# One table of PSUM banks, merged rotary products and moves, and a new hand order in a six-layer windowed-attention kernel

## Chip, cores and metric

The kernel runs on one core of one Trainium2 chip. The metric is the device time of one execution in microseconds (us).

## What is computed

The input is 16 sequences of 256 tokens and 128 features. A first adaLN block (a linear-attention form) is followed by the part that takes nearly all the time: six layers, each of windowed attention and a feed-forward network, applied to each sequence. Cut to what matters:

```
for i in range(6):
    x = attn_layer(shift_tokens(x), Wqkv[i], q_scale[i], k_scale[i], Wo[i]) + x
    x = ffn_layer(shift_tokens(x), ln_g[i], ln_b[i], W1[i], b1[i], W2[i], b2[i]) + x

attn_layer: q, k, v = 16 heads of 64 features; q, k = l2norm(.) * scale
            q, k = q*cos*s + rotate_half(q)*sin*s, the same for k with 1/s
            softmax of 8*q.k over windows of 32 queries by 64 keys, masked; times v; times Wo
ffn_layer:  (x - mean)/sqrt(var + 1e-5)*g + b, W1 to a and gate, a*gelu(gate), W2, + b2
```

## The kernel before

Each of the 6 x 16 = 96 pairs of layer and sequence ("batch" in the code) goes through one software pipeline. A **period** issues, on every engine, one fixed list of steps (`PE_ORDER`, `DVE_ORDER`, `ACT_ORDER`, `POOL_ORDER`, `SP_ORDER`, lines 51 to 68), and `walk` (line 365) repeats it 98 times. A step belongs to one of three stages: the next batch (projection, norms, rotary, move), the current one (scores, softmax, values), or the last one (output projection, feed-forward). There is no planner at run time: the order was written out by hand, and each engine is strictly in order, so a step that waits holds all behind it. All x stay in SBUF, features on partitions, tokens on columns.

The steps, with the line of their code:

- **XS** (DVE, 995): shifts x into `xs`. **PA/PB 0..3** (PE, 1296): projection of keys (0, 1) and queries (2, 3), first and second half of the head features, one full bank of 512 columns each. **RA/RB** (DVE, 1009): products of a bank with the rotary tables, two instructions of 512 columns a bank. **QA/QB** (ACT, 748): squares of the same bank; it is free when both have read it. **AD** (POOL, 625): adds two products, of 1024 columns. With `AD3` the last query half is there.
- **NK/NQ, CK/CQ, TK/TQ, RTK/RTQ** (PE 1307, DVE 1038, PE 1316, ACT 759 and 764): norms of keys and queries. **RK, TU, UC, KN, KM** (POOL, PE, DVE 1018, PE 1332, DVE 1025): the key's norm turned, spread over its rows and multiplied into `ks`, two instructions of 512 columns for each of two banks.
- **MK, MQ** (SP, `move`, line 499): moves `ks` to `kt` and `qs` to `qt`, 1 MB each, to the layout of the scores. Each is 8 DMAs of 32 partitions. MQ waits for `AD3`, MK for both KM; SP's list has MQ ahead of MK.
- **S0, S1** (PE, 1351 and 1359): a mask and 128 small matmuls of scores for each half of the sequence, into two banks `score_ps` that both halves use in turn. **M** (DVE, 1043 and 1048): row maxima. **E** (ACT, 792): exponentials, 16 a half in four parts of four, each with its sum. **AR, AN, DT** (DVE 1070, POOL 607, DVE 1056): reciprocals, scaling, transpose.
- **XT, XC** (PE 1341, DVE 1031): x turned, then copied to SBUF as values. **PV** (PE, 1373): attention times x, four banks a half; **OC** (ACT 774, DVE 1063): eight copies of these banks to `att_t`.
- **WO 0..3** (PE, 1386): output projection in four parts. **XA** (DVE, 1086 and 1087): its result plus x, shifted. **XB** (DVE, 1092): its result plus x, kept as `x1`. **CEN, SQ, VAR, LN, XG** (PE 1405, ACT 800, PE 1408, ACT 805 and 809, DVE 1097): normalisation. **UP, G, H** (PE 1418, ACT 816, DVE 1104): W1, gelu, product. **DN, X** (PE 1425, DVE 1111): W2, and the new x from it, a bias and `x1`. **LG, LE** (ACT, 767 and 769): loads of the activation tables for gelu and for exp and ln.
- **MW, MC** (PE 1237, ACT 732): a quarter of the next layer's folded weights and its copy, in 4 periods of 16 in the first five layers. **BI** (PE 1399): bias products, once a layer.

PSUM has 8 banks: two are `score_ps`, one is `small_ps` (norms), and five are shared by the table `BANK_OF` (line 69). `users_before` (375) and `bank_free` (1254) find for each step which step used its bank last, and make PE wait until that has been read.

Of the kernel before, what the change touches and what calls it, by code (L numbers as in the profile page):

```python
# [13 lines left out]
P = 128  # L14
# [17 lines left out]
MOVES = 8  # L32
# [19 lines left out]
S0 PB0 PA0 PB1 WO0 PA1 WO1 PA2 PB2 PA3 NK S1 TK WO2 PB3 BI WO3 TU XT CEN KN1 VAR NQ KN0 UP0 UP1 TQ UP2 PV0 DN PV1  # L52
# [17 lines left out]
PB0:3 PA0:4 PB1:2 WO0:0 PA1:1 PA2:3 PB2:2 PA3:4 PB3:2 TU:1 XT:3 CEN:4 KN1:0 KN0:1 UP0:3 UP1:0 UP2:2 PV0:4,0,3,1  # L70
DN:2 PV1:1,0,3,4 BI:4 MW:3,4
# [63 lines left out]
BANKS = 5  # L135
HALF_BANK = ("WO", "CEN", "DN", "TU", "BI", "MW")


def build(nc, t):

    with ExitStack() as ctx:
# [7 lines left out]
        score_ps = [ctx.enter_context(nc.psum_tensor(f"score_ps{e}", [P, 512], F32)) for e in range(2)]  # L149
        bank_ps = [ctx.enter_context(nc.psum_tensor(f"bank_ps{i}", [P, 512], F32)) for i in range(BANKS)]  # L150
        ring_ps, out_ps = bank_ps[0:3], bank_ps[3:5]
        small_ps = ctx.enter_context(nc.psum_tensor("small_ps", [P, 512], F32))
        norm2_ps = small_ps[:, 0:TOKENS]
        norm2_t_ps = small_ps[:, TOKENS:2 * TOKENS]
# [49 lines left out]
        neg_max = sb("neg_max", [P, HEADS])  # L204
# [7 lines left out]
        x1 = sb("x1", [P, TOKENS])  # L212
# [17 lines left out]
        def carve(parts, *shape):  # L230
# [196 lines left out]

        var_ps = bank_ps[BANK_OF["CEN",][0]][:, TOKENS:2 * TOKENS]
# [19 lines left out]
        def _(sp):  # L448
# [183 lines left out]
        def _(act):  # L632
# [108 lines left out]
            def step(s, g, b, parity, layer):  # L741
# [8 lines left out]
                if kind in ("RTK", "RTQ"):  # L750
# [5 lines left out]
                    else:  # L756
# [3 lines left out]
                                         norm2_t_ps.rearrange("p (t u m) -> p t u m", t=TILES, u=QUADS)[:, :, :, 0:4],  # L760
# [68 lines left out]
        def _(dve):  # L829
            start_with_credit(dve, x2_ready, o_dve, turn_ready, xs_ready, prod_ready, clamped, rkt_ready, kn_ready,  # L830
                              max_ready, nb_ready, inv_ready, b1_added, x1_ready, xs1_ready, xg_ready,
# [157 lines left out]
            def step(s, g, b, parity, layer):  # L989
# [9 lines left out]
                if kind in ("RA", "RB"):  # L999
# [19 lines left out]
                if kind == "KM":  # L1019
# [13 lines left out]
                if kind in ("CK", "CQ"):  # L1033
# [55 lines left out]
                if kind == "XB":  # L1089
# [419 lines left out]
```

## Time and profile before

| | |
|---|---|
| three runs | 3557.83, 3560.40, 3561.59 us; median 3560.4 us |
| the profiled execution | 3550.04 us |
| its span, first to last instruction | 3548.2 us |
| busy: PE / PE weight loads / DVE / ACT / POOL | 90% / 63% / 72% / 75% / 41% |
| mean granted TensorE clock | 0.991 |

The span is what the rows below measure. Busy shares say how full each engine is; of PE they are an upper estimate, since matmuls overlap and their ends are modelled. The chain that ended last tells what the end of the kernel hung on, step by step.

### The profile page before, as it was taken

Reading aid. Unit: us, or ns where it says so; the run is one execution under the profiler, and the core shown is the slowest. Engines: PE = TensorE matmul, PEld = TensorE weight load, DVE = VectorE, ACT = ScalarE, POOL = GpSimd, SP = SyncE. Lnnn points to the kernel's source line nnn. Section 1 sums busy time; section 2 is a strip of 40 time slices with the busy share of each in tenths; the row PEclk is TensorE's granted clock in tenths of the full one; section 3 lists DMA queues with packets and bytes.
Section 4 is the critical chain, followed back from the end, with each engine's and each line's share of the span. In section 5 each row is a group of like instructions: output and inputs, shape, how many; then the busy total and the mean of one; then the engine's idle time right before and its main releaser. Section 6 shows DMA issues by size and latency. Waiting matters only on the chain.

```text
span 3548.2 us, 108211 instructions
## 1 busy us (share of the span) xinstructions
PE 3190.6 (90%) x41340; PEld 2236.6 (63%) x41532; DVE 2549.7 (72%) x5331; ACT 2659.3 (75%) x8985; POOL 1446.0 (41%) x1276
## 2 busy tenths in 40 slices
PE   6779998999999999999999999999999999999997
PEld 4446666666666666666666666666666666666664
DVE  5667776777777777777777777777777677777774
ACT  5657777877777777777778777777877777777875
POOL 2234343543434354343444344443434354343441
PEclk9989999999999999999999999999999999999998
DMA  2032322223232222323232332223232232323221
GB/s 71 1 73 50 91 57 65 74 60 73 67 73 52 70 74 60 84 56 73 49 85 55 73 80 54 69 65 73 52 88 60 62 76 59 73 49 73 56 66 49
DMA packets 249016, 229.76 MB, mean 65 GB/s; under 512 B 26995, under 2 KB 246662, under 8 KB 247734
## 3 DMA queue, kind: packets, MB, share of 16 engines
q1 hardware_dynamic: 248502, 222.83, 26.1%
q8 instruction: 332, 5.44, 0.6%
q14 instruction: 182, 1.49, 0.1%
HBM read 19.30 MB, written 2.10 MB: 6 GB/s over the span
## 4 chain that ended last, share of the span: by engine, by line
PE 55%; SPq 17%; issue 7%; DMA 5%; ACT 4%; POOL 4%; DVE 3%; DVEq 0%; ACTq 0%
PE bank_ps L1296 19%; SPq L503 17%; PE bank_ps L1386 15%; PE score_ps L1359 8%; DMA kt<-ks 5%; PE bank_ps L1373 4%; POOL qs L625 4%; PE small_ps L1307 3%; ACT probs L792 2%; PE bank_ps L1425 2%; PE score_ps L1351 1%; DVE prod L1009 1%; PE small_ps L1316 1%; PE bank_ps L1408 1%; PE bank_ps L1405 1%
## 5 line engine op out<-in xcount | busy, mean ns | idle before, releaser
L792 ACT ACTIVATE probs<-score_ps,neg_max,rq 128x64 f32<-128x64 f32 x3072 | 1206.8, 426 | 290.1 <-DVE neg_max L1048 290.1
L1009 DVE TENSOR_TENSOR prod<-bank_ps,tables 128x512 f32<-128x512 f32 x1536 | 948.7, 679 | 293.2 <-PE bank_ps L1296 285.3
L625 POOL TENSOR_TENSOR ks<-prod 128x1024 f32<-128x1024 f32 x192 | 455.2, 2371 | 1243.3 <-DVE prod L1009 1243.3
L1296 PE MATMUL bank_ps<-xs,wqk 128*128 128x256 f32 x3072 | 738.2, 383 | 9.6 <-issue 5.3
L1386 PE MATMUL bank_ps<-att_t,fold 128*128 128x256 f32 x3072 | 729.0, 380 | 2.0 <-ACT att_t L774 1.7
L792 ACT ACTIVATION_READ_ACCUMULATOR probs<-score_ps,neg_max,rq 128x1 f32 x3072 | 694.8, 226 | 0.0
L1296 PEld LDWEIGHTS bank_ps<-xs,wqk 128*128 128x128 f32 x3072 | 575.9, 190 | 96.3 <-issue 7.7
L1386 PEld LDWEIGHTS bank_ps<-att_t,fold 128*128 128x128 f32 x3072 | 577.4, 191 | 78.0 <-ACT att_t L774 2.5
L748 ACT ACTIVATE square<-bank_ps,biases 128x512 f32<-128x512 f32 x768 | 504.2, 704 | 75.9 <-PE small_ps L1307 63.0
L607 POOL TENSOR_TENSOR probs<-probs,inv_sums 128x512 f32<-128x512 f32 x384 | 397.1, 1045 | 385.4 <-DVE inv_sums L1070 385.4
L625 POOL TENSOR_TENSOR qs<-prod 128x1024 f32<-128x1024 f32 x192 | 453.8, 2363 | 205.6 <-DVE prod L1009 205.6
L774 ACT ACTIVATE att_t<-bank_ps 128x512 f32<-128x512 f32 x480 | 255.5, 596 | 287.9 <-PE bank_ps L1373 287.9
L1373 PE MATMUL bank_ps<-turned,x 32*128 32x512 f32 x3072 | 385.6, 614 | 77.9 <-DVE hidden L1104 64.6
L1043 DVE TENSOR_REDUCE row_max<-score_ps 128x8 f32<-128x512 f32 x384 | 247.2, 686 | 200.3 <-PE score_ps L1359 195.8
L1359 PEld LDWEIGHTS score_ps<-kt,qt 64*32 64x32 f32 x24576 | 255.1, 105 | 154.4 <-DMA kt<-ks 95.8
L1359 PE MATMUL score_ps<-kt,qt 64*32 64x64 f32 x24576 | 287.4, 226 | 66.9 <-DMA kt<-ks 61.9
L1063 DVE COPY att_t<-bank_ps 128x512 f32<-128x512 f32 x288 | 190.0, 688 | 200.3 <-PE bank_ps L1373 200.3
L1418 PE MATMUL bank_ps<-xg,w 128*128 128x256 f32 (+1 forms) x1152 | 293.4, 392 | 31.5 <-DVE xg L1097 31.5
L1373 PEld LDWEIGHTS bank_ps<-turned,x 32*128 32x128 f32 x3072 | 155.8, 184 | 229.5 <-issue 229.5
L1056 DVE STREAM_TRANSPOSE turned<-probs 128x512 f32<-128x512 f32 x384 | 269.7, 703 | 7.1 <-POOL probs L607 2.9
L1418 PEld LDWEIGHTS bank_ps<-xg,w 128*128 128x128 f32 (+1 forms) x1152 | 195.6, 180 | 86.8 <-DVE xg L1097 58.4
L1025 DVE TENSOR_TENSOR ks<-ks,bank_ps 128x512 f32<-128x512 f32 x384 | 243.9, 675 | 3.3 <-PE bank_ps L1332 3.3
(181 smaller groups left out, 3180.6 us busy)
## 6 DMA issues: line engine op xcount, KB each, us to landing
qt<-qs SPq DMA_DIRECT2D x768, 128.0 KB, 2.5
kt<-ks SPq DMA_DIRECT2D x768, 128.0 KB, 2.5
wqk<-in_L_ffn_Wqkv SPq DMA_DIRECT2D x6, 1024.0 KB, 5.0
wv_turned<-in_wv_turned SPq DMA_DIRECT2D x6, 512.0 KB, 4.9
wo<-in_L_ffn_Wo SPq DMA_DIRECT2D x6, 512.0 KB, 5.9
out_dram<-ks SPq DMA_DIRECT2D x16, 128.0 KB, 1.9
w<-in_L_ffn_W SPq DMA_DIRECT2D x6, 341.0 KB
x_all<-in_L_attn_x SPq DMA_DIRECT2D x3, 512.0 KB, 6.0
```

What stands on the lines that cost most here:

```text
L503: sp.dma_start(dst.rearrange("p (u b) c -> p u b c", b=2)[row_:row_ + HALF, :, r // 2, :], src[HALF * r:HALF * (r + 1), a, :, :]).then_inc ...
L607: pool.tensor_tensor(probs[i][:, part, :, :].rearrange("p j e k -> p (j e) k"), probs[i][:, part, :, :].rearrange("p j e k -> p (j e) k"), ...
L625: pool.tensor_tensor(dst, prod_a[p % 2], prod_b[p % 2], ALU.add).then_inc(rot_ready, 1)
L748: nc.scalar.activation(square[p % COUPLES][a][:, :], bank_of(("PB" if a else "PA", p)), ACT.Square, bias=zero_col[:, :]).then_inc(sq_ready, 1)
L792: last = nc.scalar.activation(probs[i][:, j, e, :], score_ps[e][:, KEYS * j:KEYS * (j + 1)], ACT.Exp, bias=neg_max[:, h:h + 1], scale=rq[p ...
L1009: last = V.tensor_tensor((prod_b if a else prod_a)[p % 2][:, f, :] .rearrange("p (u c) -> p u c", u=2), bank.rearrange("p (u c) -> p u c", ...
L1056: V.transpose(turned[:, i, 8 * c:8 * c + 8, :].rearrange("p h k -> p (h k)"), probs[i][:, 4 * c:4 * c + 4, :, :].rearrange("p j e k -> p ( ...
L1296: last = mm(bank_of(s)[:, TOKENS * f:TOKENS * (f + 1)], wqk[:, n, 2 * c + f, a, :], xs[:, WINDOW:PADDED], start=True, stop=True)
L1359: last = mm(score_ps[e][WINDOW * w:WINDOW * (w + 1), KEYS * j:KEYS * (j + 1)], qt[64 * e:64 * e + 64, j, q0:q0 + WINDOW], kt[64 * e:64 * e ...
L1373: last = mm(bank_of(s, w), x2[rows, parity, k, i, :], turned[rows, i, :, WINDOW * k:WINDOW * (k + 1)], start=(k == 0), stop=(k == 1))
L1386: last = mm(bank_of(("WO", 0)), fold[layer % 2][:, h, :], att_t[:, h, :], start=(h == 0), stop=(h == HEADS - 1))
L1418: last = mm(bank_of(s)[0:size, TOKENS * n:TOKENS * (n + 1)], w1[layer % 2][:, col:col + size], xg[:, :], start=True, stop=True)
```

## The change

`score_ps` and `small_ps` are dropped as separate users: all 8 banks are in `BANK_OF`, the scores of each half have two banks of their own, the norms of keys and of queries have one bank each that others use too, and `bank_free` waits for their readers (the exponentials, the logarithm of the norm). WO and DN use one bank: DN adds its products onto those of WO (`start=False`), so that XB and `x1` go away and X reads that one bank. The two products of RA/RB become one instruction of 1024 columns, and so do the two of KM. A move is 4 DMAs of 64 partitions, the two head halves interleaved row by row. XC goes from DVE to ACT, as does one OC (six on ACT and two on DVE, from five and three). All lists and the table are new:

```diff
-MOVES = 8
+MOVES = 4
 PE_ORDER = """
-S0 PB0 PA0 PB1 WO0 PA1 WO1 PA2 PB2 PA3 NK S1 TK WO2 PB3 BI WO3 TU XT CEN KN1 VAR NQ KN0 UP0 UP1 TQ UP2 PV0 DN PV1
+PB1 PA1 S1 S0 PB0 PA0 WO0 PA2 WO1 PB2 NK WO2 PA3 TK BI WO3 PB3 CEN TU XT VAR KN1 NQ KN0 UP0 UP1 UP2 TQ PV1 DN PV0
 MW
 DVE_ORDER = """
-XS M0 RA0 RB0 RB1 AR00 RA1 RA2 RB2 RA3 CK DT00 M1 RB3 BI XA XB AR10 AR01 UC XC KM1 XG KM0 CQ DT01 AR11 H0 H1 DT11
-DT10 H2 OC00 OC03 X OC12
+XS RB1 RA1 M1 RB0 RA0 M0 AR10 RA2 CK RB2 AR11 DT10 RA3 BI XA RB3 UC DT11 AR00 KM1 XG CQ KM0 DT00 H0 AR01 H2 H1 DT01
+OC13 OC12 X
 ACT_ORDER = """
-E00 E01 QA0 QB0 QB1 E02 QA1 E03 QA2 QB2 RTK QA3 E10 E11 E12 SQ QB3 LN E13 LG G0 G1 G2 LE OC02 OC01 RTQ OC11 OC13
-OC10 MC
+QA1 QB1 E10 E11 E12 QA0 QB0 E13 E00 E01 QA2 RTK E02 QA3 QB2 SQ QB3 LN E03 LG G0 XC G1 G2 LE RTQ OC10 OC00 OC03 OC02
+OC01 OC11 MC
 POOL_ORDER = """
-AD0 AN00 AD1 TB0 AD2 RK AD3 TB1 AN01 AN11 AN10
+AD0 AN10 AD1 TB0 AD2 RK AN11 AD3 TB1 AN00 AN01
 BANK_OF = """
-PB0:3 PA0:4 PB1:2 WO0:0 PA1:1 PA2:3 PB2:2 PA3:4 PB3:2 TU:1 XT:3 CEN:4 KN1:0 KN0:1 UP0:3 UP1:0 UP2:2 PV0:4,0,3,1
-DN:2 PV1:1,0,3,4 BI:4 MW:3,4
+PB1:6 PA1:3 S1:1,2 S0:5,0 PB0:6 PA0:4 WO0:7 PA2:3 PB2:4 NK:6 PA3:2 PB3:3 CEN:6 TU:2 XT:1 KN1:2 NQ:3 KN0:4 UP0:2
+UP1:0 UP2:4 PV1:1,5,6,2 PV0:2,4,0,1 BI:6 MW:6,3
@@ move
-                    for r in range(4):
-                        row_ = DIM_HEAD * (r % 2) + HALF * a
-                        sp.dma_start(dst.rearrange("p (u b) c -> p u b c", b=2)[row_:row_ + HALF, :, r // 2, :],
-                                     src[HALF * r:HALF * (r + 1), a, :, :]).then_inc(done, 16)
+                    for half in range(2):
+                        sp.dma_start(dst.rearrange("p (u b) c -> p u b c", b=2)[a::2, :, half, :],
+                                     src[64 * half:64 * half + 64, a, :, :]).then_inc(done, 16)
@@ RA, RB
-                    for f in range(2):
-                        last = V.tensor_tensor((prod_b if a else prod_a)[p % 2][:, f, :]
...
+                    V.tensor_tensor((prod_b if a else prod_a)[p % 2].rearrange("p f (u c) -> p f u c", u=2),
+                                    bank.rearrange("p (o u c) -> p o u c", o=1, u=2).to_broadcast([P, 2, 2, TOKENS]),
+                                    tables[:, n, a, :, :].rearrange("p f (o c) -> p f o c", o=1)
+                                    .to_broadcast([P, 2, 2, TOKENS]), ALU.mult).then_inc(prod_ready, 1)
@@ KM
+                    k_ = ks[:, :, 2 * c:2 * c + 2, :].rearrange("p a u c -> p a (u c)")
+                    V.tensor_tensor(k_, k_, twice(bank_of(("KN", c))), ALU.mult).then_inc(kn_ready, 1)
@@ M
-                    V.scalar_tensor_tensor(out=neg_max[:, :], in0=row_max[:, :, :].rearrange("p j e -> p (j e)"),
+                    V.scalar_tensor_tensor(out=neg_max[:, i, :], in0=row_max[:, :, :].rearrange("p j e -> p (j e)"),
@@ bank_free
+                    if u[0] in ("NK", "NQ"):
+                        pe.wait_ge(logs_ready, at(gu, 2, int(u[0] == "NQ") + 1))
+                    if u[0] == "S":
+                        pe.wait_ge(exp_ready, at(gu, TILES * PARTS, rank(ACT_ORDER, ("E", u[1], PARTS - 1), "E") + 1))
@@ DN
-                        last = mm(bank_of(s), w2[layer % 2][0:size, c, :], hidden[0:size, c, :], start=(c == 0),
-                                  stop=(c == FCHUNKS - 1))
+                        last = mm(bank_of(("WO", 0)), w2[layer % 2][0:size, c, :], hidden[0:size, c, :], start=False,
+                                  stop=(c == FCHUNKS - 1), skip_group_check=True)
```

The way the norms are computed is unchanged.

## Rows read from the trace of the kernel before

**Rows 1.** The profile's page: busy time by engine, and the chain by engine.

```profile
PE 3190.6 (90%) x41340; PEld 2236.6 (63%) x41532; DVE 2549.7 (72%) x5331; ACT 2659.3 (75%) x8985; POOL 1446.0 (41%) x1276
PE 55%; SPq 17%; issue 7%; DMA 5%; ACT 4%; POOL 4%; DVE 3%; DVEq 0%; ACTq 0%
```

**Rows 2.** Line 995 (XS, once a period): durations, first and last start.

```profile
L995 DVE TENSOR_SCALAR xs<-x_all x96: 273/275/286, 162.9 to 3446.8; 64x256 f32<-64x256 f32 x96
```

**Rows 3.** Busy time in a stretch: span, PE, PEld, DVE, ACT, POOL, clock, DMA share, GB/s.

```profile
720.00:1270.00 550.00, 504.76 (x6782) 355.10 (x6812) 404.45 (x813) 422.87 (x1424) 235.60 (x200) 1.00 0.28 68
```

**Rows 4.** The chain that ended last, 1734 to 1757 us: start, us, what.

```profile
1734.26 1.41 PE score_ps L1359 x91
1735.67 0.37 PE small_ps L1316 x2
1736.04 1.73 PE bank_ps L1386 x8
1737.77 0.88 PE bank_ps L1296 x4
1738.71 0.57 issue
1739.28 0.69 DVE prod L1009
...
1740.04 2.36 POOL qs L625
...
1742.49 0.59 SPq L503
...
1752.93 2.44 DMA kt<-ks
1755.41 1.48 PE score_ps L1359 x91
```

**Rows 5.** Busy time in three stretches of a move, columns as in rows 3.

```profile
1743.00:1744.00 1.00, 1.00 (x18) 0.42 (x16) 0.83 (x2) 0.76 (x3) 0.40 (x1) 1.00 0.20 50
1745.00:1748.00 3.00, 2.97 (x14) 2.15 (x14) 2.38 (x6) 2.97 (x9) 0.85 (x1) 1.00 0.84 199
1748.00:1753.00 5.00, 4.10 (x30) 2.31 (x34) 4.07 (x8) 3.35 (x7) 1.20 (x2) 1.00 0.83 194
```

**Rows 6.** PE's timeline, one period on: start, us, what, idle before.

```profile
1766.52 1.07 PE L1307 MATMUL small_ps<-square,head_ones 128*32 128x256 f32 x16
...
1782.53 2.00 PE L1373 MATMUL bank_ps<-turned,x 32*128 32x512 f32 x16 [0.69 <-DVE hidden L1104]
1784.46 1.56 PE L1425 MATMUL bank_ps<-hidden,w 128*128 128x256 f32 x6
...
1789.31 1.48 PE L1359 MATMUL score_ps<-kt,qt 64*32 64x64 f32 x128 [0.65 <-DMA kt<-ks]
```

**Rows 7.** ACT's timeline in that period: exponentials, squares, tables, gelu, copies.

```profile
1758.46 0.41 ACT L792 ACTIVATE probs<-score_ps,neg_max,rq 128x64 f32<-128x64 f32 x1 [2.44 <-DVE neg_max L1048]
...
1761.54 1.87 ACT L748 ACTIVATE square<-bank_ps,biases 128x512 f32<-128x512 f32 x3
...
1779.75 1.28 ACT L767 ACT_TABLE_LOAD   x1
1781.05 1.30 ACT L816 ACTIVATE gate<-bank_ps,b_full 128x256 f32<-128x256 f32 x3
...
1788.18 1.58 ACT L774 ACTIVATE att_t<-bank_ps 128x512 f32<-128x512 f32 x3 [1.98 <-PE bank_ps L1373]
```

**Rows 8.** Groups by line, DVE: busy us, mean ns | idle before.

```profile
L1009 DVE TENSOR_TENSOR prod<-bank_ps,tables 128x512 f32<-128x512 f32 x1536 | 948.7, 679 | 293.2 <-PE bank_ps L1296 285.3 <-issue 6.7 <-POOL ks L625 1.0
L1031 DVE COPY x<-bank_ps 128x512 f32<-128x512 f32 x96 | 64.6, 673 | 0.3 <-PE bank_ps L1341 0.3
L1092 DVE TENSOR_TENSOR x<-bank_ps,x_all 128x256 f32<-128x256 f32 x96 | 40.8, 425 | 3.0
```

**Rows 9.** Timeline, the folding of weights: two starts of MW on PE, one MC on ACT.

```profile
1648.85 0.72 PE L1237 MATMUL bank_ps<-wo,wv_turned 64*128 64x128 f32 x8 [1.29 <-ACT att_t L774]
1684.05 0.71 PE L1237 MATMUL bank_ps<-wo,wv_turned 64*128 64x128 f32 x8 [1.29 <-ACT att_t L774]
...
1721.12 0.66 ACT L732 ACTIVATE fold<-bank_ps 128x256 f32<-128x256 f32 x2 [0.41 <-PE bank_ps L1237]
```

**Rows 10.** Line 1359 (scores): what PE sat idle for before it, us and times.

```profile
  DMA kt<-ks: 157.7, 130
```

More of the change, by code:

```diff
@@ L132, in copies @@
     return [x for x in order if x[0] == "OC"]
-BANKS = 5
-HALF_BANK = ("WO", "CEN", "DN", "TU", "BI", "MW")
+BANKS = 8
+HALF_BANK = ("WO", "CEN", "TU", "BI", "MW")
 def build(nc, t):
@@ L146, in sem @@
             return ctx.enter_context(nc.semaphore(name))
-        score_ps = [ctx.enter_context(nc.psum_tensor(f"score_ps{e}", [P, 512], F32)) for e in range(2)]
         bank_ps = [ctx.enter_context(nc.psum_tensor(f"bank_ps{i}", [P, 512], F32)) for i in range(BANKS)]
[L151 to L154, printed above, removed]
+        ring_ps, out_ps, score_ps, small_ps = bank_ps[0:3], bank_ps[3:5], bank_ps[5:7], bank_ps[7]
         ident = sb("ident", [P, P])
@@ L426, in bank_of, with norm_banks @@
             return bank[:, 0:TOKENS] if s[0] in HALF_BANK else bank[:, :]
+        def norm_banks(n):
+            bank = bank_of(("NQ",) if n else ("NK",))
+            return bank[:, 0:TOKENS], bank[:, TOKENS:2 * TOKENS]
         var_ps = bank_ps[BANK_OF["CEN",][0]][:, TOKENS:2 * TOKENS]
@@ L769, in step @@
                     nc.scalar.preload_act_table_set(LN_EXP_SET)
+                if kind == "XC":
+                    act.wait_ge(x_turned, at(g, 1, 1))
+                    if g >= 2:
+                        act.wait_ge(pv_ready, at(g - 1, TILES))
+                    nc.scalar.activation(x2[:, parity, :, :, :].rearrange("p k i c -> p (k i c)"), bank_of(("XT",)),
+                                         ACT.Copy).then_inc(x2_ready, 1)
                 if kind == "OC":
@@ L792, in step @@
                             last = nc.scalar.activation(
-                                probs[i][:, j, e, :], score_ps[e][:, KEYS * j:KEYS * (j + 1)], ACT.Exp,
-                                bias=neg_max[:, h:h + 1], scale=rq[parity][:, i, h:h + 1],
+                                probs[i][:, j, e, :], bank_of(("S", i), e)[:, KEYS * j:KEYS * (j + 1)], ACT.Exp,
+                                bias=neg_max[:, i, h:h + 1], scale=rq[parity][:, i, h:h + 1],
                                 accum_out=sums[i][:, h:h + 1])
@@ L1068, in step @@
                     part = slice(4 * c, 4 * c + 4)
-                    dve.wait_ge(exp_ready, at(g, TILES * PARTS, PARTS * i + 2 * (c + 1)))
+                    last_part = max(rank(ACT_ORDER, ("E", i, 2 * c + k), "E") for k in range(2))
+                    dve.wait_ge(exp_ready, at(g, TILES * PARTS, last_part + 1))
                     V.reciprocal(inv_sums[i][:, part, :].rearrange("p j e -> p (j e)"), sums[i][:, 8 * c:8 * c + 8]
@@ L1088, in step @@
                                     x_all[64:P, b * TOKENS:(b + 1) * TOKENS - 1], ALU.add).then_inc(xs1_ready, 1)
-                if kind == "XB":
-                    dve.wait_ge(wo_ready, at(g, 1, 1))
-                    dve.wait_ge(x_ready, at(g, 1))
-                    V.tensor_tensor(x1[:, :], bank_of(("WO", 0)), x_all[:, columns(b)], ALU.add
-                                    ).then_inc(x1_ready, 1)
                 if kind == "XG":
@@ L1109, in step @@
                     dve.wait_ge(xs1_ready, at(g, 1, 1))
-                    dve.wait_ge(x1_ready, at(g, 1, 1))
-                    V.scalar_tensor_tensor(out=x_all[:, columns(b)], in0=bank_of(("DN",)), scalar=vecs[layer % 2][:, 2:3],
-                                           in1=x1[:, :], op0=ALU.add, op1=ALU.add).then_inc(x_ready, 1)
+                    V.scalar_tensor_tensor(out=x_all[:, columns(b)], in0=bank_of(("WO", 0)), scalar=vecs[layer % 2][:, 2:3],
+                                           in1=x_all[:, columns(b)], op0=ALU.add, op1=ALU.add).then_inc(x_ready, 1)
             walk(DVE_ORDER, step)
@@ L1282, in _ @@
             first_proj = next(x for x in PE_ORDER if x[0] in ("PA", "PB"))
+            first_scores = next(x for x in PE_ORDER if x[0] == "S")
+            first_up = next(x for x in PE_ORDER if x[0] == "UP")
             first_kn = next(x for x in PE_ORDER if x[0] == "KN")
@@ L1358, in step @@
                                 q0 = P * i + WINDOW * w
-                                last = mm(score_ps[e][WINDOW * w:WINDOW * (w + 1), KEYS * j:KEYS * (j + 1)],
+                                last = mm(bank_of(s, e)[WINDOW * w:WINDOW * (w + 1), KEYS * j:KEYS * (j + 1)],
                                           qt[64 * e:64 * e + 64, j, q0:q0 + WINDOW],
```

63 lines of the change are left out of this document (26 added, 37 removed).

## The prediction

> **What bounds the kernel now.** I read the page first [rows 1]: no engine but PE is near full, and PE's 90% is an upper estimate. The chain that ended last holds PE for 55% only; 17% is SP issuing DMAs and 5% a DMA landing. So something outside PE closes the loop. The length of a period comes from the shift step, which runs 96 times [rows 2]: (3446.8 - 162.9) / 95 = 34.57 us. In a steady stretch [rows 3] PE is busy 504.76 of 550 us, that is 31.7 of 34.57, at a clock of 1.00; a fourth of the periods also fold weights (0.7 us), so bare PE work is about 31.5 and a period has some 2.9 us without. That is the ceiling of any new order: 95 x 2.9 = 275 us.
>
> The chain in order of time [rows 4] shows the loop. Scores at 1734.26, PE work to 1738.7, the last query products, POOL's last addition (2.36) to 1742.40, SP issuing 16 DMAs from 1742.49, the last at 1752.93, which lands 2.44 later, at 1755.37; scores 0.04 later. From the first issue to the landing of the keys: L = 12.9 us. PE's wait for that landing is 157.7 us in all [rows 10], 1.6 a period, and 0.65 in the period of [rows 6], which lasts 1789.31 - 1755.41 = 33.9. The old order has the move so close to the bound that S1, WO2 and PB3 stand before it and the next scores right behind.
>
> **The change, part by part.** *Order.* I walk one period of the new lists with durations of the old rows; 0 is the end of PV0, where PB1 starts. PE pieces: a projection bank 0.87 (0.88 with x4), a WO part 1.73, TK 0.37, one S 1.41 and about 0.45 for its two masks [rows 4], NK 1.0, PV 1.95, DN 1.5 (from start to next start) [rows 6].
> PE up to PB3's end: 8 banks 6.9, two S 3.7, four WO 6.9, NK and TK 1.4, together 18.9. None of these waits in the walk: the bank of PB1, which PB0 takes again, is read by ACT at 4.9, and PB0 comes at 5.4; PB3 waits for QA2, ready at 16.6. DVE stands free for RB3 (XA ends at 19.0), so RB3 20.2, AD3 22.65. The move starts at T = 22.65.
> ACT: S1 ends at 3.6, M1 (two maxima and the negation) takes 1.6, so the first exponential is at 5.25. From there to the last gelu ACT has 8 parts of exponentials at 1.54 (eight instructions take 3.08 [rows 7]) = 12.3, six squares at 0.62 = 3.7, the key's norm 0.65, SQ 0.45, LN 1.0, a table load 1.28, three gelus 1.3, the moved XC 0.6: 21.3, and 0.6 of waits (CEN, VAR), so 27.2. Then H2 and H1 on DVE to 28.2, DN (behind PV1, 26.5 to 28.4) to 29.9, PV0 to 31.95. PE's own work ends there too: 31.5 plus a wait of 0.5 for XG. **The walk gives 32.0.**
> *Moves.* The next keys are needed at 32.0 + 1.73 (PB1, PA1) + 0.45 = 34.15, so L may be 34.15 - 22.65 = 11.5 before PE waits. What is L with 8 DMAs of 256 KB in place of 16 of 128? Upper end 12.9, nothing gained: the DMA engines are already 83 to 84% busy at 194 to 199 GB/s [rows 5], and the bytes (2.1 MB) are the same. Lower end: the gaps go and the rate is that of a full share, 199 / 0.84 = 237 GB/s, so 8.9 us, plus 1.0 before bytes flow (50 GB/s at 1743 us) [rows 5] and 0.4 to the end: 10.3. Nothing excludes worse either, as half the writes now go to every second row. I take the middle, 11.6: SP issues half as often, but the data does not shrink. Cost on the path about 0.1.
> This is where the Trainium skill speaks against the change. SBUF — State Buffer, section on the DMA port swizzle, says that rows 0 to 63 reach no more ports than rows 0 to 31, so a transfer of 64 rows is no faster than one of 32; each new move still reads from 64 adjacent rows. By that rule L stays near the 12.9 of the trace and the time is that of the second rival; the 199 GB/s of [rows 5] fit it as well as they fit the pace of issue.
> *Products.* 8 pairs of 0.679 + 0.61 become one of 1024 columns. Bounds: no gain (1.29), or one fixed part less (1.18). The same for KM. I take 1.2; on the path it is 0.1, in RB3. With XB (0.425) and XC (0.673) gone too [rows 8], DVE drops by about 3 us a period, and was not the bound: worth nothing by itself, its cover is PE's 31.5.
> *XC and one OC on ACT:* 0.6 + 0.53 more. XC lies in the chain of ACT above, so it is in the 32.0; the six OC run behind PV1 and PV0, ahead of QA1, which waits for RA1 till 3.5 anyway.
> *Residual in PSUM, own score banks:* no PE work. S0 can follow S1 at once, and the bank of the scores is held longer: UP1 waits for E03 (24.0) and comes at 24.5, so it is free by half a microsecond.
> *Folding.* New wait: MW writes banks 6 and 3, and the very next steps PB1 and PA1 want them. PB1 waits for MC, which on ACT stands behind five OC (2.65) after PV0; then 0.66 [rows 9]: PB1 starts at 3.4 instead of 0, with all of PE queued behind it. 20 periods x 3.4 = 68 us. Before, these periods are 35.2 apart [rows 9], up to 36.3, some 1.6 over the others, of which the waiting DMA hid part. BI now costs its 2 us in full: 6 x 2 = 12.
>
> **Sum.** Before: 20 folding periods at 35.8 and 75 at (3284 - 716) / 75 = 34.24. That is 0.35 above the period of [rows 6]; such scatter I add to the walk too. After: 95 x (32.0 + 0.1 + 0.35) = 3083, plus 68 and 12 = 3163, against 3284. Gain 121; start and end I leave unchanged. In the profiled execution, 3550.04 us (span 3548.2), that makes 3429; the median of the runs is 10 higher, 3560.4, so **3440 us**.
>
> **Rivals.**
> *The moves keep their time* (L = 12.9, the port rule). From the scores (2.15) to the move (22.65) are 20.5 us, so the loop is 20.5 + 12.9 = 33.4 a period, 1.3 above the 32.1 taken, in the 75 periods without folding: + 97, so 3537. For: DMA share 0.83 and equal bytes. Against: gaps in that share, and SP's 0.6 for each issue. Chance 0.14.
> *ScalarE becomes the bound.* In the walk ACT has 0.6 us of slack in 22 us, and everything (M1, exponentials, gelu, DN, PV0) hangs on it in one chain. If waits of 0.7 appear that the walk does not see: 95 x 0.7 = 67, so 3507. For: 422.87 busy of 550 [rows 3] and 1.1 us more. Against: nothing in the rows shows such a wait now. Chance 0.20.
> *All hidden:* L near 10.3, scatter and waits at half, period 31.7 + 0.2: 95 x 0.55 = 52 less and folding partly covered, 5: 3383. Chance 0.10.
> *Slower: the merged moves are slower than the old ones.* Writes to every second row at a lower rate, L above 13.3 decides (20.5 + 13.3 + 0.35 + a folding share of 0.45 = 34.6, the old mean). At L = 14.2, a rate near 170 GB/s: period 34.7 + 0.35, folding then costs 3.4 - 2.7: 95 x 35.05 + 14 + 12 = 3356, + 72, so 3632. For: no row shows such a pattern. Against: the runs stay 1 KB on both sides, as before. Chance 0.08.
> *Forecast:* chance 0.48, its own range 3405 to 3480.
>
> **Numbers.** 3440. The range reaches to most of the all-hidden case and of the moves that keep their time: 3390 to 3540; outside lie half of the first, a third of the second and the slower one. A measurement tells 0.2%, 7 us, from no change. Faster: forecast, ACT, all hidden, nearly all of the kept moves, 0.88; within 0.2% 0.03; slower 0.09.
>
> **What would show it.** Right: starts of XS 33.0 to 33.6 apart on average; PE's wait for the landed keys well under 1.6 a period; PE busy near 95% of a steady stretch; MW periods 3 us longer than the others, with PB1 waiting for MC (line 732). The 8 DMAs at a share over 0.84. Wrong: SP's issues of 0.6 grown to 1.2, or a landing 13 us after the first issue (kept or slower moves); PE waiting for DVE's `hidden` or ACT's gelu for more than 0.7 a period (ScalarE); the product of 1024 columns well over 1.3 us.

## The result, and the profile after

The changed kernel takes 3635.2 us (median of 4 runs, 3632.3 to 3644.6) against 3561.0 (3557.8 to 3561.6): ratio 1.0215, 95% interval 1.0194 to 1.0236. It is 2.1% slower. I had forecast 3440, and gave slower a chance of 9%, by another mechanism. The profiled execution took 3632.3 us, its span is 3630.5.

The page (busy time by engine, the granted clock in 40 slices, the chain by engine; the answer to [rows 1]):

```profile
PE 3234.1 (89%) x41340; PEld 2265.5 (62%) x41532; DVE 2446.7 (67%) x4083; ACT 2756.6 (76%) x9177; POOL 1443.1 (40%) x1276
PEclk9889999999999999999999999999999999999999
PE 56%; SPq 10%; DMA 9%; issue 8%; POOL 6%; DVE 4%; ACT 2%; DVEq 0%; ACTq 0%; POOLq 0%
```

DVE lost 103 us of busy time, where about 3 us a period (285 us) were forecast; where the rest went stands in the section on the hardware. SP's issuing fell from 17% of the chain to 10%. PE, which was to be near 95% busy in a steady stretch, is busy for 498.20 of the 550 us of the stretch of [rows 3], 91%; before it was 92%. XS now starts from 163.9 to 3531.0, so a period is (3531.0 - 163.9) / 95 = 35.44 us, where before it was 34.57 [rows 2] and 33.3 was forecast.

PE's groups by line (out<-in, shapes, count | busy us, mean ns | idle before them and what ended it), the first two of the kernel before, the last two of the changed one:

```profile
L1296 PE MATMUL bank_ps<-xs,wqk 128*128 128x256 f32 x3072 | 738.2, 383 | 9.6 <-issue 5.3 <-ACT square L748 3.2 <-ACT fold L732 0.8
L1359 PE MATMUL score_ps<-kt,qt 64*32 64x64 f32 x24576 | 287.4, 226 | 66.9 <-DMA kt<-ks 61.9 <-issue 4.9
L1298 PE MATMUL bank_ps<-xs,wqk 128*128 128x256 f32 x3072 | 808.9, 398 | 65.8 <-ACT fold L731 54.2 <-ACT square L747 6.5 <-issue 3.9
L1360 PE MATMUL bank_ps<-kt,qt 64*32 64x64 f32 x24576 | 312.5, 228 | 172.6 <-issue 131.6 <-DMA kt<-ks 39.7
```

Line 1360 (1359 before) holds the score matmuls. Before, they waited 61.9 us for the keys and 4.9 on "issue", which is idle time in which the engine waited for nothing that the profile shows. Now the keys cost 39.7 and issue 131.6. Line 1298 (projections, 1296 before) shows two more things: 54.2 us of the new wait for the fold, of the kind that was forecast (68 us with all that hangs on it), and a mean of 398 ns where the old kernel had 383.

PE's timeline, the scores of six periods in a row (start, us, what, idle before). S1 is one row of 128 (shown once), S0 is cut in two by a stall:

```profile
1985.76 1.48 PE L1360 MATMUL bank_ps<-kt,qt 64*32 64x64 f32 x128
1987.71 0.44 PE L1360 MATMUL bank_ps<-kt,qt 64*32 64x64 f32 x29
...
2022.18 1.32 PE L1360 MATMUL bank_ps<-kt,qt 64*32 64x64 f32 x109
2024.66 0.41 PE L1360 MATMUL bank_ps<-kt,qt 64*32 64x64 f32 x19 [1.17 <-issue]
...
2055.56 0.82 PE L1360 MATMUL bank_ps<-kt,qt 64*32 64x64 f32 x60
2057.25 0.88 PE L1360 MATMUL bank_ps<-kt,qt 64*32 64x64 f32 x68 [0.86 <-issue]
...
2089.59 0.33 PE L1360 MATMUL bank_ps<-kt,qt 64*32 64x64 f32 x12
...
2124.08 1.12 PE L1360 MATMUL bank_ps<-kt,qt 64*32 64x64 f32 x91
2127.02 0.63 PE L1360 MATMUL bank_ps<-kt,qt 64*32 64x64 f32 x37 [1.81 <-issue]
2127.57 3.17 PE L1298 MATMUL bank_ps<-xs,wqk 128*128 128x256 f32 x8
2130.53 2.45 PE L1387 MATMUL bank_ps<-att_t,fold 128*128 128x256 f32 x8
...
2160.42 0.67 PE L1360 MATMUL bank_ps<-kt,qt 64*32 64x64 f32 x43
2162.49 1.07 PE L1360 MATMUL bank_ps<-kt,qt 64*32 64x64 f32 x85 [1.40 <-issue]
```

The stall has a place. S0's matmuls done before it are 29, 109, 60, 12, 91 and 43: each time 48 or 49 fewer than the period before, counted round a circle of 128 (29 - 48 + 128 = 109). One matmul comes with one weight load, so the circle is 256 instructions. The stall sits at a boundary that returns every 256 instructions of PE's program. Of the 97 stalls of more than 0.5 us in the whole kernel 90, one in each of 90 periods, lie in the second of the two score steps, and 7 in the first.

The stall is also not the whole of it. The two rows behind the stall at 2127.02 are 8 matmuls each; behind the stalls of 1989, 2057 and 2162 us, at full clock, the same two take 1.99 and 1.89 us, here 3.17 and 2.45. The windows around them, and two windows of the next move (us, PE, PEld, DVE, ACT, POOL, clock, DMA share, GB/s):

```profile
2122.00:2124.00 2.00, 1.71 (x129) 1.44 (x130) 0.35 (x1) 1.27 (x2) 0.00 (x0) 1.00 1.19 293
2124.00:2126.00 2.00, 1.20 (x92) 0.97 (x92) 1.12 (x3) 0.81 (x5) 0.00 (x0) 1.00 0.04 9
2126.00:2128.00 2.00, 0.98 (x39) 0.86 (x39) 0.00 (x0) 2.00 (x12) 0.00 (x0) 1.00 0.00 0
2128.00:2130.00 2.00, 2.00 (x7) 1.62 (x6) 0.93 (x1) 1.94 (x11) 0.00 (x0) 0.56 0.04 8
2130.00:2132.00 2.00, 2.00 (x7) 1.59 (x7) 1.52 (x3) 0.00 (x0) 0.00 (x0) 0.59 0.00 0
2132.00:2134.00 2.00, 2.00 (x11) 1.77 (x10) 1.97 (x4) 1.96 (x7) 1.92 (x1) 1.00 0.00 0
...
2152.00:2154.00 2.00, 2.00 (x14) 1.37 (x14) 1.79 (x4) 1.08 (x3) 0.00 (x0) 1.00 1.00 269
2154.00:2156.00 2.00, 2.00 (x18) 0.87 (x11) 0.66 (x3) 0.35 (x1) 0.00 (x0) 1.00 1.12 244
```

Here PE was idle for 1.24 us ahead of S1 (for the keys) and for 1.81 in S0; then the granted clock is 0.56 and 0.59 for 4 us, near the lower of its two levels (1.2 of 2.4 GHz), and back at 1.00. This period lies at a change of layer: the 293 GB/s of the first window are weights of the next layer, which SP issued from 2117.57 on; the keys had landed at 2122.09. The stall of 1.81 us is the longest of the six shown, and whether that traffic has a part in its length was not tried.

And the chain that ended last, the same period (start, us, what), shows why nothing covers the stall or the slow clock:

```profile
2122.13 1.48 PE bank_ps L1360 x91
...
2125.20 1.81 issue
2127.02 0.63 PE bank_ps L1360 x37
2127.64 3.10 PE bank_ps L1298 x8
2130.74 2.24 PE bank_ps L1387 x8
...
2142.64 0.43 DVE xs L1092
...
2143.11 1.23 DVE prod L1013
...
2144.40 2.38 POOL qs L624
...
2146.86 0.60 SPq L502
...
2153.80 4.63 DMA kt<-ks
2158.43 0.04 issue
2158.47 1.48 PE bank_ps L1360 x91
```

It runs from scores to scores: PE to the last projection, the last product, POOL's addition, SP, the landing. From scores to the first issue are 24.73 us where I had walked 20.5: 1.81 of stall, (3.17 - 1.99) + (2.45 - 1.89) = 1.74 of slow clock, 0.16 of issue ahead of S0's mask, and 0.5 left. From first issue to landing are 2158.43 - 2146.86 = 11.6, the middle that I took. Over all 96 periods the median is 11.5 us, and 13.1 in the kernel before.

### The profile page after: what moved, and what is told of

It is laid out like the page before. It is cut to its first block, busy times and chain, and to the rows that moved or that the text cites. A ratio compares the mean times of both kernels' runs of the same rounds, so it can differ in the third digit from the quotient of the medians.

```text
span 3630.5 us, 106382 instructions
## 1 busy us (share of the span) xinstructions
PE 3234.1 (89%) x41340; PEld 2265.5 (62%) x41532; DVE 2446.7 (67%) x4083; ACT 2756.6 (76%) x9177; POOL 1443.1 (40%) x1276
## 3 DMA queue, kind: packets, MB, share of 16 engines
q8 instruction: 331, 5.42, 0.6%
## 4 chain that ended last, share of the span: by engine, by line
PE 56%; SPq 10%; DMA 9%; issue 8%; POOL 6%; DVE 4%; ACT 2%; DVEq 0%; ACTq 0%; POOLq 0%
PE bank_ps L1387 19%; PE bank_ps L1298 15%; SPq L502 10%; DMA kt<-ks 9%; PE bank_ps L1360 8%; POOL qs L624 5%; PE bank_ps L1374 4%; PE bank_ps L1309 3%; PE bank_ps L1419 2%; DVE prod L1013 2%; PE bank_ps L1425 1%; PE bank_ps L1352 1%; DVE xs L1092 1%; ACT att_t L779 1%; PE bank_ps L1317 1%
## 5 line engine op out<-in xcount | busy, mean ns | idle before, releaser
L1013 DVE TENSOR_TENSOR prod<-bank_ps,tables 128x1024 f32<-128x1024 f32 x768 | 924.1, 1222 | 636.6 <-PE bank_ps L1298 611.5
L797 ACT ACTIVATE probs<-bank_ps,neg_max,rq 128x64 f32<-128x64 f32 x3072 | 1192.9, 416 | 123.0 <-DVE neg_max L1052 123.0
L1298 PE MATMUL bank_ps<-xs,wqk 128*128 128x256 f32 x3072 | 808.9, 398 | 65.8 <-ACT fold L731 54.2
L797 ACT ACTIVATION_READ_ACCUMULATOR probs<-bank_ps,neg_max,rq 128x1 f32 x3072 | 666.4, 217 | 0.0
L779 ACT ACTIVATE att_t<-bank_ps 128x512 f32<-128x512 f32 x576 | 301.1, 604 | 255.1 <-PE bank_ps L1374 255.1
L1360 PE MATMUL bank_ps<-kt,qt 64*32 64x64 f32 x24576 | 312.5, 228 | 172.6 <-issue 131.6
L1360 PEld LDWEIGHTS bank_ps<-kt,qt 64*32 64x32 f32 x24576 | 265.4, 107 | 275.5 <-issue 200.0
L1045 DVE TENSOR_REDUCE row_max<-bank_ps 128x8 f32<-128x512 f32 x384 | 246.5, 684 | 105.3 <-PE bank_ps L1360 105.3
L1027 DVE TENSOR_TENSOR ks<-ks,bank_ps 128x1024 f32<-128x1024 f32 x192 | 233.5, 1216 | 21.9 <-PE bank_ps L1333 21.8
L1309 PE MATMUL bank_ps<-square,head_ones 128*32 128x256 f32 x3072 | 207.3, 388 | 0.0
```

The costliest lines, as they stand in the source:

```text
L779: nc.scalar.activation(att_t[:, :, P * i + WINDOW * w:P * i + WINDOW * (w + 1)], bank_of(("PV", i), w).rearrange("p (h q) -> p h q", q=WIN ...
L797: last = nc.scalar.activation(probs[i][:, j, e, :], bank_of(("S", i), e)[:, KEYS * j:KEYS * (j + 1)], ACT.Exp, bias=neg_max[:, i, h:h + 1] ...
L1013: V.tensor_tensor((prod_b if a else prod_a)[p % 2].rearrange("p f (u c) -> p f u c", u=2), bank.rearrange("p (o u c) -> p o u c", o=1, u=2 ...
L1298: last = mm(bank_of(s)[:, TOKENS * f:TOKENS * (f + 1)], wqk[:, n, 2 * c + f, a, :], xs[:, WINDOW:PADDED], start=True, stop=True)
L1360: last = mm(bank_of(s, e)[WINDOW * w:WINDOW * (w + 1), KEYS * j:KEYS * (j + 1)], qt[64 * e:64 * e + 64, j, q0:q0 + WINDOW], kt[64 * e:64 * ...
```

## The experiments

Two theories stood at first. **A**: PE is not supplied with instructions fast enough when 512 short ones come in a row, so S0 right behind S1 stalls, and the clock falls behind the stall. **B**: the larger moves, still in flight or in the queues, hold PE up.

**e2, three steps (WO0, PB0, PA0) between S1 and S0:** S0 and WO0 change places. (The expectations of e6 and e1 speak of six steps; it is three.)

```
-PB1 PA1 S1 S0 PB0 PA0 WO0 PA2 WO1 PB2 NK WO2 ...
+PB1 PA1 S1 WO0 PB0 PA0 S0 PA2 WO1 PB2 NK WO2 ...
```

> PE's list starts PB1 PA1 S1 WO0 PB0 PA0 S0 in place of PB1 PA1 S1 S0 PB0 PA0 WO0: 3.5 us of long matmuls stand between the two runs of 128 short ones. Theory A (PE runs out of fetched instructions when two runs of 128 score matmuls and 128 weight loads stand back to back; TensorE's clock falls behind the stall): the waits for nothing visible on the score line fall from 131.6 us on PE to under 40, the busy time of the projection line falls from 809 towards the 738 of the kernel before, and the time falls by 120 to 200 us, to 3440 to 3515. Theory B (the fetch of instructions waits in the DMA engines behind the larger moves): the stall moves with S1, which still stands where the moves end, and the time stays within 30 us of 3635. Theory C (the waits are of the new order's dependences): no change or worse.

Measured 3492.9 us (3489.8 to 3496.5), ratio to before 0.9811 [0.9795, 0.9828]: 142 us less by letting two steps change places. Its score group:

```profile
L1360 PE MATMUL bank_ps<-kt,qt 64*32 64x64 f32 x24576 | 292.8, 228 | 48.9 <-DMA kt<-ks 30.6 <-issue 17.1
```

Issue falls from 131.6 to 17.1, that is by 114.5 us, with DMAs, banks and instructions as in the change. The mean granted clock rises from 0.980 to 0.984: (1 - clock) x span is 73 us in the change and 56 here, so some 17 us of the 142 are the clock. The last 11 are other waits of PE. Periods without folding now go down to 32.1 us, the 32.0 of the walk.

**e3, the change with the old 16 transfers a period.**

```
-                    for half in range(2):
-                        sp.dma_start(... [a::2, :, half, :], src[64 * half:64 * half + 64, a, :, :])
+                    for r in range(4):
+                        sp.dma_start(... [row_:row_ + HALF, :, r // 2, :], src[HALF * r:HALF * (r + 1), a, :, :])
```

> The changed kernel with its moves cut as before, 16 DMAs of 32 partitions. Theory A: the stall on the score line stays near 130 us, and the keys land later, so the time rises by 0 to 70 us (3635 to 3705). Theory B: the stall falls to the 60 us of before and the time falls by 50 us or more. If merging moves brought nothing at all: same time within 10 us.

Measured 3720.9 us (3715.9 to 3724.8), ratio 1.0447 [1.0432, 1.0463].

```profile
L1361 PE MATMUL bank_ps<-kt,qt 64*32 64x64 f32 x24576 | 324.9, 239 | 241.8 <-DMA kt<-ks 139.3 <-issue 102.2
```

The stall stays (102.2) with the old transfers, so B falls. It is smaller than the 131.6 that A named, and the time is 16 us above the range that was expected: PE waits 139.3 us for the keys. Merging the transfers is worth 86 us inside the change.

**e4, the kernel before with the new transfers alone** (the edit of e3 the other way round).

> The kernel before with one part of the change alone, the moves as 8 DMAs of 64 partitions. If the landing comes 1 to 2.5 us earlier, PE's wait for kt falls from 157.7 us to under 60 and the time falls by 60 to 130 us, to 3430 to 3500. Theory A: no new waits on the score line, 63.5 us as before. Theory B: those waits grow to over 150 us, and the gain is gone. If the port rule holds: 3560 within 10 us.

Measured 3493.8 us (3490.8 to 3495.4), ratio 0.981 [0.9795, 0.9824].

```profile
L1358 PE MATMUL score_ps<-kt,qt 64*32 64x64 f32 x24576 | 290.2, 226 | 13.2 <-issue 9.3 <-DMA kt<-ks 3.7
```

The wait for the keys falls from 61.9 to 3.7 us, and the time by 66 against the 3560.2 of the kernel before in that series. One part of the change alone gives as much as the change with its order mended (e2).

**e5, MW and MC one step earlier, the rest as changed.**

```
-...TQ PV1 DN PV0 / MW          ...RTQ OC10 OC00 OC03 OC02 OC01 OC11 MC
+...TQ PV1 DN MW PV0            ...RTQ OC10 MC OC00 OC03 OC02 OC01 OC11
```

> The changed kernel with the folding of weights one step earlier: PE ... PV1 DN MW PV0, and MC on ACT ahead of OC00, so that PB1 does not wait for MC. The 20 folding periods lose their 2.67 us of wait and about 1 us of slow clock behind it: 3635 less 50 to 75 us, 3560 to 3585. If the wait only moves to PV0 or to S1: within 15 us of 3635.

Measured 3576.1 us (3573.0 to 3584.2), ratio 1.0045 [1.0028, 1.0062]: 59 us less than the change. The wait for the fold is gone from line 1297 (1298 before the edit) and its mean is down to 390:

```profile
L1297 PE MATMUL bank_ps<-xs,wqk 128*128 128x256 f32 x3072 | 789.5, 390 | 14.0 <-ACT square L746 7.3 <-issue 4.7 <-DVE xs L1000 1.1
```

The stall is larger than in the change (PE waits 156.6 us on issue at the score matmuls), and yet the mean granted clock is higher, 0.986 against 0.980. So the slow clock of the change comes about as much from the wait for the fold as from the stall.

**e6, both edits of order.**

> The change as it was made, with two edits of order: S0 stands six steps behind S1 (as in e2_far_apart), and MW and MC stand one step earlier (as in e5_fold_early). If the two costs are separate, PE running dry in 256 short score matmuls in a row and PB1 waiting for the fold, their gains add: 3635 - 142 - 59 = 3434 us, PE's wait on issue at the score matmuls stays near 17 us in all, and no matmul of L1298's successor waits for the fold. If both edits only uncover the same loop (the moves, whose landing PE awaits for 30.6 us in all in e2_far_apart), the second is worth under 20 us and the time is 3475 or more, with the awaited time on kt<-ks above 50 us.

Measured 3423.1 us (3422.1 to 3427.0), ratio 0.9612 [0.9593, 0.9631]. The two costs are separate and the gains add: 3434 was the sum, 11 more came.

```profile
L1359 PE MATMUL bank_ps<-kt,qt 64*32 64x64 f32 x24576 | 292.0, 226 | 56.3 <-DMA kt<-ks 33.9 <-issue 20.9
```

**e7, e2 with S1's instructions twice in a row.** A rival to A was left: that something about S0 beside S1 stalls (its banks, its half of qt and kt).

```
+                    for again in range(2 if s == first_scores else 1):
                         for e in range(2): mm(... mask_bf ..., start=True, stop=False)
                         for j in range(PAIRS): ... mm(... qt ..., kt ...)
```

> e2_far_apart (3492.9 us), but the masks and the 128 matmuls of S1 are issued twice, one set behind the other, into the same two banks; the second set starts the sums afresh, so what is computed stays. Bare PE work of this: 1.41 + 0.45 = 1.86 us a period, 96 x 1.86 = 178 us. Theory A (any 256 short matmuls with their 256 weight loads in a row outrun the supply of instructions, and the clock falls behind the stall): PE's wait on issue at the score matmuls is back above 100 us in all where e2_far_apart has 17, and the time is some 140 us over the bare sum, 3760 to 3840. Rival B (what stalled was S0 beside S1: other banks, other columns of qt and kt, its place beside the products): the set added reads and writes what the first does, so there is no stall, issue stays under 30 us in all, and the time is 3650 to 3690.

Measured 3842.4 us (3838.9 to 3847.1), ratio 1.0788 [1.0766, 1.081]: 349 over e2, of which 178 are bare work. That is 2 us above what A gave (3760 to 3840), and far from what B gave. Its score group, and one period (S1, the copy, then the step that follows):

```profile
L1361 PE MATMUL bank_ps<-kt,qt 64*32 64x64 f32 x36864 | 461.7, 229 | 174.1 <-issue 141.4 <-DMA kt<-ks 31.2
```

```profile
1702.33 1.48 PE L1361 MATMUL bank_ps<-kt,qt 64*32 64x64 f32 x128 [1.02 <-DMA kt<-ks]
1703.74 0.60 PE L1353 MATMUL bank_ps<-mask_bf,ident_bf 128*128 128x512 bf16 x2
1704.28 1.19 PE L1361 MATMUL bank_ps<-kt,qt 64*32 64x64 f32 x98
1706.89 0.45 PE L1361 MATMUL bank_ps<-kt,qt 64*32 64x64 f32 x30 [1.43 <-issue]
1707.28 1.99 PE L1388 MATMUL bank_ps<-att_t,fold 128*128 128x256 f32 x8
```

The copy has S1's banks and operands and stalls all the same (141.4 us in all): of 106 stalls of more than 0.5 us at the score matmuls 87 lie in the copy. So it is the instructions in a row. In this period 1.99 us follow, the time at full clock: after 1.02 and 1.43 us idle the granted clock stayed at 1.00, after 1.24 and 1.81 above it fell.

**e1, one WO step (1.73 us) between the scores.** It is 8 matmuls with their 8 weight loads; the expectation, which says 4 matmuls and 8 instructions, counts half.

```
-PB1 PA1 S1 S0 PB0 PA0 WO0 PA2 WO1 PB2 NK WO2 ...
+PB1 PA1 S1 WO0 S0 PB0 PA0 PA2 WO1 PB2 NK WO2 ...
```

> The changed kernel with one step between the two scores in place of six: PB1 PA1 S1 WO0 S0 PB0 PA0 PA2 ... WO0 is 4 matmuls of some 0.43 us, 1.73 us of PE work for 8 instructions. Theory A in its simple form (the supply lags while 256 short instructions run and catches up while long ones do): 1.73 us is more than the stall of 1.0 to 1.5 us that it has to make up, so most of the gain of e2_far_apart is here already: PE's wait on issue at the score matmuls 17 to 50 us in all and 3495 to 3535 us. Rival (what counts is how many instructions come in a stretch of several us, whatever a short pause does): issue above 80 us in all, 3570 to 3635.

Measured 3573.5 us (3566.3 to 3581.6), ratio 1.003 [1.0021, 1.004]. The wait came out as A has it (issue 17.5, as in e2), the time did not: 81 us over e2, above the 3495 to 3535 expected. It lies in the range of the rival, whose sign (issue above 80 us) did not come.

```profile
L1360 PE MATMUL bank_ps<-kt,qt 64*32 64x64 f32 x24576 | 296.1, 227 | 76.0 <-DMA kt<-ks 57.9 <-issue 17.5
L1324 PE MATMUL bank_ps<-ident_bf,rk_bf 128*48 128x128 bf16 x192 | 28.7, 233 | 42.0 <-POOL rk_bf L600 41.9
L624 POOL TENSOR_TENSOR qs<-prod 128x1024 f32<-128x1024 f32 x192 | 453.7, 2363 | 12.2 <-DVE prod L1013 11.6 <-ACT rk L763 0.6
```

Here S0 still stands ahead of PB0 and PA0, so the first key products are late; POOL, which in e2 idles 138.2 us ahead of the query additions, idles 12.2 and sets the pace: PE waits 41.9 for the key norm from POOL (7.9 in e2), and 57.9 for the keys (30.6). The profiled executions of e1 and e2 are 88 us apart: 34 are the wait for the key norm, 27 the wait for the keys, and some 26 the clock (0.977 against 0.984). These are costs of e1's own order, which has PB0 behind both scores and WO0, and no part of what e2 gained over the change. Against the change, e1 loses the same 114 us of stall and gets 31 at the key norm, 18 at the keys and about 10 of clock back.

**e8, the products and the key scalings of 1024 columns alone, on the kernel before** (the cut shows the products).

```
-                    for f in range(2):
-                        last = V.tensor_tensor(prod[..., f, :], bank, tables[:, n, a, f:f + 1, :], ALU.mult)
+                    V.tensor_tensor(prod, bank (twice, stride 0), tables[:, n, a, :, :], ALU.mult)
```

> The kernel before with one part of the change alone: each rotary product in one instruction of 1024 columns, and the key scaling in one. DVE's share falls by about 0.9 us a period (8 x 0.09 of products, two key scalings), PE's work is as it was. Theory (DVE is off the path but for the last product before the move): 0 to 0.15 us a period, so 3546 to 3560 us. Rival (DVE's products set when the move starts, through the eight banks that they free for PE): more than 0.3 us a period, under 3530. Below nothing: if an instruction twice as long makes POOL's addition wait longer for its first half, up to 0.5 us a period slower, 3608.

Measured 3558.4 us (3551.6 to 3563.7), ratio 0.9986 [0.9975, 0.9998]: worth 1 to 9 us, inside the 3546 to 3560 expected for an engine that does not bound.

**e9, e6 with POOL's tables of the next layer behind the key norm.**

```
-AD0 AN10 AD1 TB0 AD2 RK AN11 AD3 TB1 AN00 AN01
+AD0 AN10 AD1 AD2 RK AN11 AD3 AN00 TB0 AN01 TB1
```

> e6_both with POOL's TB0 and TB1 (the tables of the next layer, made once a layer) behind RK, so that the key norms no longer wait behind them at a change of layer. Theory: the five changes of layer each lose the wait of some 3 us that PE has there at TU and PV, so 15 us less than e6_both, ratio of the two near 0.9956. Rival (PE's wait there only moves on to the landing of the keys or to the next products, which need the tables): within 5 us of e6_both.

Measured 3409.3 us (3405.6 to 3418.8) against 3422.1 to 3427.0 of e6, ratio to before 0.9568 [0.9545, 0.959]: 14 us, 15 expected. This is the fastest version here, 4.3% under the kernel before.

**e10, e6 with the old 16 transfers.**

> e6_both (3423.1 us) with the 16 moves of 128 KB a period of the kernel before in place of the 8 of 256 KB. Theory (the walk: scores at 2.15, move at 22.65, so the loop of a period is 20.5 + L; with L = 12.9 it is 33.4 before scatter, and the moves set the period where they are not merged): PE's wait for the landing of the keys goes from 33.9 to above 120 us in all and the time is 3423 + 95 x (0.9 to 1.4) = 3508 to 3556 us. Rival (the new order gives the move enough room whatever its pace, and the gain of 86 us of merging in e3_old_moves came from the stalls around it): under 3470.

Measured 3565.0 us (3553.3 to 3577.7), ratio 1.0014 [0.9996, 1.0032]; PE waits 172.2 us for the keys. The moves bind, by 9 us more than the upper end. Merged transfers are worth 142 us in the mended order, 86 in the changed one, 66 in the old.

## Why the prediction was wrong

**The step that failed** is in the part on the residual and the score banks: "S0 can follow S1 at once". I priced two S as 2 x (1.41 + 0.45) and took PE's pieces as things that can be put side by side in any order. Rows of the old kernel show an S only apart from the other, with 4.9 us of issue in all; no row showed two in a row, and for that the text had no bound, though it was the one place in PE's new list where two runs of 128 short matmuls meet. The runs show 131.6 us of stall on the loop, and some 17 us of slower clock that go with it (e2). Without it (e2) the kernel is 3493, inside the range; with the folding mended too (e6) 3423.

**From 3440 to 3635,** 195 us: e2 takes back 142. The other 53 are smaller terms of the same walk. The periods of e2 sum to 3225 (starts of XS, 164.2 to 3389.4) against my 3163. The 20 folding periods are 36.6 long, not 35.85 (15 us). The other 75 are (3225 - 20 x 36.6) / 75 = 33.24, not 32.6 (47 us): of that 14 are the changes of layer, where the key norm waits behind the tables on POOL (e9), and 21 the keys, awaited for 30.6 us in all where I had 0.1 a period; 12 stay without a cause. That is 62; a start and end 2 us shorter, and a median of e2 that is 3 and not 10 over its profiled execution, give 9 back.

**The walk of one period** was right for what it contained: 32.0 against 32.1 to 32.2 for the shortest periods of e2 and e6, with the 0.39 us wait for XG in each.

**Folding:** the wait was in the right place (PB1 behind MC), 2.68 us instead of 3.4. Its whole cost was near what I put down, (3493 - 3423) / 20 = 3.5 a period, in part because the clock is often lower after it: the eight matmuls behind such a wait take 3.43, 3.02, 2.55 and 1.96 us in the first four foldings of e2, at a granted clock of 0.55, 0.62, 0.74 and 1.00.

**The moves:** L = 11.6 was right (median 11.5 over 96 periods), though as the middle of two bounds, not as a derived value. The Trainium skill, "SBUF — State Buffer", says in its section on the DMA port swizzle that 64 rows are no faster than 32; that does not decide here. The merged transfers run at 269 and 244 GB/s at shares of 1.00 and 1.12 in the last two windows above, over the 199 at 0.84 of [rows 5]; from first issue to landing of the keys it is 183 GB/s in the median of all periods, against 162 before, and 66 to 142 us come of it. The rival that they keep their time, and the one that they become slower, are both refuted by e4. One reading of mine was wrong, without a part in the sum: the 157.7 us of [rows 10] add the wait of the matmuls (61.9) and that of the weight loads beside them (95.8) for the same landings. PE's own wait was 0.64 us a period, not 1.6, as the 0.65 of [rows 6] already said.

**ScalarE as the bound:** PE waits for DVE's `hidden`, which hangs on the gelu, for 9.0 us in all at PV and 1.5 at DN, where that rival needed 67.

**The rival on the slow side** had the right size, 3632, for the wrong reason. The result was in none of my cases, and 0.09 for slower was too little for a change that rewrites the order of all engines: unseen neighbourhoods deserved a chance of their own.

## What the runs showed of the hardware that I had not expected

**Instructions come to PE in blocks of 256, and where PE stalls for one, it comes some 3 us or more after the boundary before it.** The page lists a DMA queue for instructions with as many packets as PE's program has blocks: 5.42 MB / 331 = 16.4 KB each, and 331 x 256 = 84,736, where the trace has 84,724 instructions of PE: 41,340 matmuls, 41,532 weight loads and 1,852 waits and the like.

```profile
q8 instruction: 331, 5.42, 0.6%
```

Such a packet shows in the period of the first stall above (1985.76 to 1989.38), where the moves have landed and nothing else is in flight: what was moved from 1986 to 1988 us, 40 slices of 0.05 us, GB/s:

```profile
GB/s 0 0 0 0 0 0 0 0 0 0 0 0 0 0 0 0 0 0 328 0 0 0 0 0 0 0 0 0 0 0 0 0 0 0 0 0 0 0 0 0
```

S1 began at 1985.76. The stall in S0 came after 29 matmuls, so the boundary before it lies 256 instructions earlier, at S1's matmul 31 (two masks with their loads count), at 1986.1. The packet is seen at 1986.9, and PE goes on past the next boundary at 1989.4. From boundary to boundary that is 3.3 us. Over the 97 stalls of the changed kernel PE goes on 2.9 us after the boundary before at the earliest and 3.5 in the median (68 of them between 2.9 and 3.7); over the 106 of e7 it is 3.0 and 3.5. In e7 all 106 stalls lie at the same place of the 256. And in each of the 97 and of the 106 PE goes on 1.2 to 1.7 us after a packet of this queue has ended. Scores run through 256 instructions in 1.9 us (from S1 at 2122.13 to S0 at 2124.08 are 260 of them, masks counted), so the second boundary in a row comes some 1.4 us too soon, as the stalls of 0.9 to 1.8 above have it. That a new block is fetched only when one is used up, and that one S alone gets by because one block is in hand, is my reading of these times; that the stall hangs on the count of instructions in a row is shown by e1, e2 and e7, and that PE waits for a block by its place and by the packets.

The Trainium skill, "Runtime: NRT & Kernel Launch", section "Instruction fetch mechanics", says that the program is refilled in 16 KiB blocks of 256 instructions and that crossing a boundary is mostly hidden. The trace agrees with the block; that it is hidden holds for one S (issue 4.9 us in the 192 of the kernel before) and not for two in a row (131.6 us).

**The clock can make a stall twice as long, but mostly does not.** The stall of 1.81 us (after 1.24 idle ahead of S1) was followed by 4 us at a granted clock of 0.56 to 0.59, which cost 1.74 more; the one of 1.43 in e7 by none. In all, (1 - clock) x span of the profiled executions is 73 us in the change, 56 without the stall (e2), 50 without the wait for the fold (e5), 34 without both (e6), and 82 in e1, which has no stall but longer waits for POOL and the keys. The mean of the projection line goes with it: 398 ns in the change, 392, 390, 389, and 397 in e1. What decides when the clock falls was not tried.

**A short instruction of DVE lasted until POOL was done.** The last instruction of M (line 1052) works on 16 columns and took 0.17 us in 97 of 192 cases. In the other 95, each the M0 of a period, it took 1.24 us in the median, and each time it ended within 0.04 us after an addition of POOL that had begun before it. In the kernel before 5 of 192 were long, and the mean was 205 ns (line 1048).

```profile
L1052 DVE SCALAR_TENSOR_TENSOR neg_max<-row_max,rq 128x16 f32<-128x16 f32 x192 | 134.5, 700 | 6.7
2132.08 2.36 POOL L624 TENSOR_TENSOR ks<-prod 128x1024 f32<-128x1024 f32 x1 [17.91 <-DVE prod L1013]
2133.23 1.25 DVE L1052 SCALAR_TENSOR_TENSOR neg_max<-row_max,rq 128x16 f32<-128x16 f32 x1
```

These are 95 us (134.5 against 39.5) that DVE did not lose; the merged products gave 25 us where 8 x 0.09 a period (68 us) were forecast. No run takes M0 away from POOL's addition, so what it costs is open.

## What to carry to other kernels

Price a pair of steps, not only a step: where a reorder puts two runs of many short instructions on one engine next to each other, count the instructions and the microseconds they last, and if no row of the trace shows such a neighbourhood, give it a bound and a chance. In a kernel whose period is a loop through several engines (scores, projections, products, moves, scores) any stall in the part that the chain goes through counts, and so can a step put ahead of the loop's first link (S0 in e1); spread dense steps between slow ones, and put those that feed the loop first. Try the parts of a large change one by one: here one small edit, the merged moves, gave 66 us alone, and two edits to the order turned 2.1% slower into 3.9% faster.
